# Splitting of K moved out of the state space stage, and B and C spread by one bf16 matmul of three parts

**Profile.** One profiled execution on the slowest core, in us unless ns is written; L12 is line 12 of the kernel. 1 busy time (PEld: TensorE's weight loads), 2 busy tenths in 40 slices (PEclk: granted clock), 3 DMA queues, 4 the chain that ended last, 5 costly groups with the idle time before them and its releaser, 6 DMA issues. The chain is left out here.

```text
span 524.7 us, 9212 instructions; the slowest of 8 cores (519.5 to 525.5 us)
## 1 busy us (share of the span) xinstructions
PE 479.9 (91%) x3156; PEld 338.3 (64%) x3156; DVE 346.9 (66%) x762; ACT 244.3 (47%) x469; POOL 148.9 (28%) x248
## 2 busy tenths in 40 slices
PE   8499998788999998799866899999999999997996
PEld 7256455567999997699855655545555554544876
DVE  6549999749999895312357967778787777511442
ACT  3267664133344444354449244456646544463321
POOL 9425566305778873000101001111111111110100
PEclk9559997899999999989897999999999999999899
DMA  6900001123331000598420054000550130000800
GB/s 132 311 12 1 1 0 49 33 81 111 115 97 45 1 2 0 138 235 188 126 53 2 0 121 110 1 0 2 112 119 1 25 95 2 2 2 1 236 6 9
DMA packets 21095, 33.79 MB, mean 64 GB/s; under 512 B 5657, under 2 KB 12878, under 8 KB 21050
## 3 DMA queue, kind: packets, MB, share of 16 engines
q1 hardware_dynamic: 20650, 32.37, 23.8%
q0 software_dynamic: 400, 0.84, 0.7%
HBM read 20.43 MB, written 0.11 MB: 39 GB/s over the span
## 5 line engine op out<-in xcount | busy, mean ns | idle before, releaser
L1897 ACT ACTIVATE cross_p<-cross_s_ps 125x896 f32<-125x896 f32 x96 | 88.2, 918 | 89.6 <-PE cross_s_ps L1816 89.6
L1943 DVE TENSOR_TENSOR cross_top<-cross_a_ps,cross_top 125x448 f32<-125x448 f32 x158 | 91.1, 618 | 33.9 <-PE cross_a_ps L1774 33.9
L1458 POOL TENSOR_TENSOR cross_ring<-cross_ring,cross_shift 125x224 f32<-125x224 f32 x87 | 63.9, 769 | 28.9 <-ACT cross_shift L1432 16.7
L1919 POOL COPY cross_v<-all_v 125x64 f32<-125x64 f32 x96 | 22.5, 237 | 169.3 <-PE cross_o_ps L1835 169.2
L1400 PE MATMUL cross_o_ps<-cross_ctx_n,cross_ring 125*112 125x129 f32 x384 | 57.1, 276 | 0.7 <-ACT cross_ring L1443 0.7
L1816 PE MATMUL cross_s_ps<-cross_s_x,keys_k_x 128*125 128x448 bf16 x192 | 56.4, 376 | 0.0
L1835 PE MATMUL cross_o_ps<-cross_p,cross_v 125*20 125x224 f32 x768 | 55.2, 360 | 0.7 <-ACT cross_p L1897 0.7
L1400 PEld LDWEIGHTS cross_o_ps<-cross_ctx_n,cross_ring 125*112 125x112 f32 x384 | 52.2, 176 | 3.7 <-ACT cross_ring L1443 1.4
L1365 PE MATMUL cross_s_ps<-cross_q,context_ctx_t 128*125 128x224 f32 x192 | 51.5, 358 | 1.3 <-PEq L31 1.1
L1816 PE MATMUL cross_s_ps<-cross_s_y,keys_k_y 128*125 128x448 bf16 x192 | 52.0, 352 | 0.0
L1774 PE MATMUL cross_a_ps<-cross_s_y,keys_k_y 128*125 128x448 bf16 x174 | 48.7, 357 | 0.8 <-DVE cross_s_y L1926 0.6
(11 more groups left out here) (322 smaller groups left out, 780.2 us busy)
## 6 DMA issues: line engine op xcount, KB each, us to landing
experts_w<-in_L_ffn_W SPq DMA_DIRECT2D x8, 512.0 KB, 8.0
context_ctx_t<-in_ctx_t SPq DMA_DIRECT2D x4, 750.0 KB, 10.9
cross_ctx_n<-in_ctx_n SPq DMA_DIRECT2D x4, 750.0 KB
keys_k_x<-all_k_hi SPq DMA_DIRECT2D x32, 93.8 KB
keys_k_x<-all_k_mid SPq DMA_DIRECT2D x32, 93.8 KB
cross_mask<-in_mask SPq DMA_DIRECT2D x4, 656.2 KB
keys_k_y<-all_hidden SPq DMA_DIRECT2D x4, 656.2 KB
experts_gu<-in_L_ffn_gate_up_w SPq DMA_DIRECT2D x4, 512.0 KB
```

Of the source, the lines that this page charges most:

```text
L1458: nc.gpsimd.tensor_tensor(ring[:, m % RING, :], ring[:, m % RING, :], shift[m // KT % 2][:, :], ALU.add).then_inc(shifted_p, 1)
L1897: nc.scalar.activation(p[m % NP][:, :, :], s_ps[0:KP, GU * (m % 2):GU * (m % 2) + GU, 0:GQ], ACT.Exp)\
L1943: nc.vector.tensor_tensor(top[n % 2][:, k, :], bank, top[n % 2][:, k, :], ALU.max)\
```

**Timings so far.**

| what | us |
|---|---|
| time, median of 3 (lowest to highest) | 528.06 (524.62 to 530.01) |
| the profiled execution, its own time | 528.02 |
| its span, core 7 | 525.5 |
| convolution of mamba, start of DVE's first operation to xc | 9.07 to 19.57 |
| first operation of the scan loop (DVE L1194) | 31.12 |
| last scan (DVE L1207) begins | 93.13 |
| last operation of mamba (DVE L1242) begins | 100.38 |
| first score of cross0 (PE L1365) | 109.77 |
| first gelu of experts0 (ACT L327) | 219.90 |
| last operation of experts0 (DVE L352) begins | 248.90 |

**Computes.**

```python
x = x + mamba(layernorm(x));  x = x + cross_attention_8_heads(layernorm(x), ctx_1024, mask)
x = x + gelu_experts(layernorm(x));  x = x + min_gru(layernorm(x))
x = x + cross_attention_32_heads(layernorm(x), ctx_1024);  x = x + silu_experts(layernorm(x))

# inside mamba, 56 steps, 256 channels, 16 states
x_dbl = x_conv @ x_proj_w.T;  dt_low, Bm, Cm = split(x_dbl, (64, 80))
dt = softplus(dt_low @ dt_proj_w.T + dt_proj_b)
h = exp(dt * A) * h + (exp(dt * A) - 1) / safe_A * Bt * xt
y = sum_over_states(h * Ct) + D * xt
# inside the second cross attention: K = ctx_1024 @ Wk + bk, V = ctx_1024 @ Wv, ctx 1500 long
```

**Change tried.** In mamba, units of K are only projected and read (by ACT, as float32 into one large tile); the split into three bf16 parts moves to experts0. V is read by ACT, one unit in every second round; four of its 12 units and two of the four folds of weights move into the lead of cross0. B and C are laid out three times over the partitions, in three bf16 parts of which each is what the former left over, and spread by one bf16 matmul instead of a float32 one. POOL makes the diagonals only after the convolution and with another operation, and no longer makes the 16 x 2048 selector. D * xt is summed by PE. The last product with C is DVE's. The last output matmul has the 224 real columns instead of 228.

```diff
+    SPLIT = (2, 4, 6, 8, 10, 12, 12, 12, 12)
...
                 router.gpsimd(pool)
+                for u in range(B * NKC):
+                    laid.lower_parts(pool, u)
...
+                laid.highest(act, 0)
                 norm.scalar(act, n, var_ps)
+                laid.highest(act, 1)
                 router.scalar(act)
...
+                    for u in range(SPLIT[e], SPLIT[e + 1]):
+                        laid.highest(act, u)
...
+                laid.remainder(dve, 0)
+                laid.remainder(dve, 1)
+                laid.keys.rows(ident)
                 dve.wait_ge(router.gates, 1)
                 for e in range(E):
+                    for u in range(SPLIT[e], SPLIT[e + 1]):
+                        laid.remainder(dve, u)
...
-        self.hi, self.mid, self.low = (r.sb(f"k_{n}", [D, B, S2], BF16) for n in ("hi", "mid", "low"))
+        self.k_all = r.sb("k_all", [D, B + 1, S2])
...
+    def high(self, b):
+
+        return self.k_all[:, b, :].bitcast(BF16)[:, 0:S2]
+
+    def middle(self, b):
+        return self.k_all[:, b, :].bitcast(BF16)[:, S2:2 * S2]
...
-    def tensor(self, pe, u):
+    def project_k(self, pe, u):
...
-        if self.last_use(self.v_ps, u):
-            pe.wait_ge(self.v_read, self.last_use(self.v_ps, u))
+    def project_v(self, pe, u, bank, read):
+
+        nc, (b, at) = self.nc, self.third(u)
+        if read:
+            pe.wait_ge(self.v_read, read)
+        t = 4 * (u % NKC)
         for n in range(4):
-            mm = nc.tensor.matmul(self.v_ps[u][0:KP, 128 * n:128 * n + 128], self.ctx_t[:, b, t + n, :],
+            mm = nc.tensor.matmul(bank[0:KP, 128 * n:128 * n + 128], self.ctx_t[:, b, t + n, :],
                                   self.w[:, 2, :], start=True, stop=True)
         mm.then_inc(self.v_mm, 1)
...
-    def middle(self, act, u):
-        b, at = self.third(u)
-        act.wait_ge(self.k_left, u + 1)
-        self.nc.scalar.activation(self.mid[:, b, at], self.k_rest[u % 3][:, :], ACT.Copy).then_inc(self.k_mid, 1)
-
-    def scalar(self, act, u):
+    def read_k(self, act, u):
         nc, (b, at) = self.nc, self.third(u)
         act.wait_ge(self.k_mm, u + 1)
-
-        if u >= 3:
-            act.wait_ge(self.k_left, u - 2)
-        nc.scalar.activation(self.k_f[u % 3][:, :], self.k_ps[u][:, 0:KC], ACT.Identity,
+        nc.scalar.activation(self.k_all[:, b + 1, at], self.k_ps[u][:, 0:KC], ACT.Identity,
                              bias=self.bias[:, 1:2]).then_inc(self.k_read, 1)
-        act.wait_ge(self.k_read, u + 1)
-        nc.scalar.activation(self.hi[:, b, at], self.k_f[u % 3][:, :], ACT.Copy).then_inc(self.k_high, 1)
-        if u >= 1:
-            self.middle(act, u - 1)
-
-    def last_middle(self, act):
-        self.middle(act, B * NKC - 1)
-
-    def vector(self, dve, u):
-        nc, (b, at) = self.nc, self.third(u)
-
-        dve.wait_ge(self.k_high, u + 1)
-        if u >= 3:
-            dve.wait_ge(self.k_done, u - 2)
-        nc.vector.tensor_tensor(self.k_rest[u % 3][:, :], self.k_f[u % 3][:, :], self.hi[:, b, at], ALU.subtract)\
-            .then_inc(self.k_left, 1)
-        dve.wait_ge(self.v_mm, u + 1)
+
+    def read_v(self, act, u, bank):
+        b, at = self.third(u)
         t = 4 * (u % NKC)
-        nc.vector.tensor_copy(self.v[:, b, t:t + 4, :], self.v_ps[u][0:KP, :].rearrange("p (t f) -> p t f", t=4))\
-            .then_inc(self.v_read, 1)
-
-    def gpsimd(self, pool, u):
-        b, at = self.third(u)
-        pool.wait_ge(self.k_mid, u + 1)
-        self.nc.gpsimd.tensor_tensor(self.low[:, b, at], self.k_rest[u % 3][:, :], self.mid[:, b, at], ALU.subtract)\
-            .then_inc(self.k_done, 1)
...
-                pe.wait_ge(loaded, 80)
+                pe.wait_ge(loaded, 64)
                 pe.wait_ge(xc_ready, 2)
-                for k, (w, rows) in enumerate(((w_low, R), (w_b, N), (w_c, N))):
-                    pe.wait_ge(proj_read, k + 1)
+                pe.wait_ge(proj_read, 1)
+                for u in range(2):
+                    mm = nc.tensor.matmul(p_ps[0][0:R, 0:PC], w_low[:, u, :], xc[:, u, :],
+                                          start=(u == 0), stop=(u == 1))
+                mm.then_inc(low_done, 1)
+                norm.keep_clock(bc_ps[0][:, 0, :], 3)
+                pe.wait_ge(low_read, 1)
+                for u in range(2):
+                    mm = nc.tensor.matmul(y_ps[u][:, 0:PC], w_dt[:, u, :], low[:, :], start=True, stop=True)
+                mm.then_inc(dt_proj, 1)
+
+                pe.wait_ge(rows_laid, 3)
+                pe.wait_ge(proj_read, 2)
+                for k in range(2):
                     for u in range(2):
-                        mm = nc.tensor.matmul(p_ps[k][0:rows, 0:PC], w[:, u, :], xc[:, u, :],
+                        mm = nc.tensor.matmul(p_ps[1][:, PC * k:PC * k + PC], w_rows[:, u, k, :], xc[:, u, :],
                                               start=(u == 0), stop=(u == 1))
-                    mm.then_inc(low_done, 1)
-                    if k == 1:
-                        pe.wait_ge(low_read, 1)
-                        for u in range(2):
-                            mm = nc.tensor.matmul(y_ps[u][:, 0:PC], w_dt[:, u, :], low[:, :], start=True, stop=True)
-                        mm.then_inc(dt_proj, 1)
-                pe.wait_ge(low_read, 3)
-                pe.wait_ge(proj_read, 4)
-                keys.tensor(pe, 0)
+                mm.then_inc(low_done, 1)
 
                 def spread(s):
 
                     if s >= 2:
                         pe.wait_ge(driven, s - 1)
                         pe.wait_ge(c_copied, s - 1)
-                    nc.tensor.matmul(bc_ps[s % 2][:, :, :].rearrange("p k n -> p (k n)"), pick[:, s, :],
-                                     bct[:, :, :].rearrange("p k n -> p (k n)"), start=True, stop=True)\
+                    nc.tensor.matmul(bc_ps[s % 2][:, :, :].rearrange("p k n -> p (k n)"),
+                                     sel[:, s:s + 1].broadcast_to([128, 128]),
+                                     bc[:, :, :].rearrange("p k n -> p (k n)"), start=True, stop=True)\
                         .then_inc(bc_ready, 1)
 
+                def skip_term():
+                    pe.wait_ge(dt_parts, 2)
+                    pe.wait_ge(spotted, 1)
+                    for u in range(2):
+                        nc.tensor.matmul(y_ps[u][:, 0:PC], diag_skip[:, u, :], xc[:, u, :], start=True, stop=False)
+
                 def sum_states(s):
 
                     if s % (N // 2) == 0:
-                        pe.wait_ge(spotted, 2 * s // N + 1)
-                    pe.wait_ge(outs, s + 1)
+                        pe.wait_ge(spotted, 1 + 2 * (2 * s // N + 1))
+                    if s < N - 1:
+                        pe.wait_ge(outs, s + 1)
+                    else:
+                        pe.wait_ge(last_out, 1)
                     for u in range(2):
-                        mm = nc.tensor.matmul(y_ps[u][:, 0:PC], diag[:, u, s, :], outp[s % NB][:, u, :],
-                                              start=(s == 0), stop=(s == N - 1))
-                    mm.then_inc(y_sums, 1)
-
-                pe.wait_ge(selectors, 4)
+                        nc.tensor.matmul(y_ps[u][:, 0:PC], diag[:, u, s, :], outp[s % NB][:, u, :],
+                                         start=False, stop=(s == N - 1)).then_inc(y_sums, 1)
+
+                pe.wait_ge(proj_read, 4)
+                keys.project_k(pe, 0)
+                pe.wait_ge(bc_parts, 4)
+                pe.wait_ge(sel_laid, 3)
                 spread(0)
                 spread(1)
-                keys.tensor(pe, 1)
-                pe.wait_ge(dt_parts, 2)
+                keys.project_k(pe, 1)
+                skip_term()
                 for s in range(N):
                     if s + 2 < N:
                         spread(s + 2)
                     if s + 2 < UNITS:
-                        keys.tensor(pe, s + 2)
-                    elif s in FOLDS:
-                        keys.fold(pe, FOLDS.index(s), p_ps)
-                    elif s == COUNT:
-                        keys.count(pe, p_ps)
+                        keys.project_k(pe, s + 2)
+                    if s % 2 == 0:
+                        keys.project_v(pe, s // 2, v_ps[s // 2], s // 2 - 1 if s >= 4 else 0)
+                    if s == COUNT:
+                        keys.count(pe, p_ps[1])
+                    elif s == FOLDS[0]:
+                        pe.wait_ge(keys.k_read, UNITS - 1)
+                        keys.fold(pe, 0, p_ps[0])
+                    elif s == FOLDS[1]:
+                        pe.wait_ge(keys.live, 2)
+                        keys.fold(pe, 1, p_ps[1])
                     if s >= 1:
                         sum_states(s - 1)
-                keys.fold(pe, 2, p_ps)
                 sum_states(N - 1)
-                keys.fold(pe, 3, p_ps)
+                pe.wait_ge(keys.fold_read, 1)
                 keys.spread_live(pe, p_ps[0])
```

(226 more changed lines are left out.)

74 lines of the change are left out of this document (30 added, 44 removed).

**Estimate beforehand.** The prediction took DVE to bound mamba where the change acts. From 528 us it took 21 off for mamba, then added 5 for cross0 and 6 for experts0: 518 us, 509 to 525 in 8 of 10 cases.

**After the run.** Before, 526.89 us (median of four runs, 524.62 to 530.01); after, 518.90 us (median of four, 509.76 to 533.41). In the profiled executions the spans of the eight cores went from 519.5 to 525.5 us down to 505.7 to 510.6 us.

The account below looks back on a forecast made before the run.

Parts of the forecast that it names:

- a gain of 21 us: Mamba, from convolution to tail: it was to end about 21 us sooner, part of which later stages give back.
- 11 us were to be lost: Cross0 and experts0: about 5 us returned in the first and about 6 us in the second.
- the convolution should lose about 6 us: Mamba's convolution: with POOL's 7.20 us of diagonals put behind it, it should shrink by some 6 us.
- The step from convolution to loop: Mamba's chain over dt: one projection and a joint pass fewer, three DVE operations more for B and C; 2 us less.
- the new round of 3.35 us: Mamba's scan loop: without K remainder and V copy, POOL's product still delays DVE's next state; round from 4.19 to near 3.35 us.
- about 10 us: Mamba's scan loop: shorter rounds, over 12 of them, with the mask additions hidden, save about 10 us.
- POOL's 1.50 us: Scan loop: the time of POOL's product, claimed still to stand in the way of DVE's next state.
- The 1.33 us: Scan loop: the part of DVE's 4.19 us round counted for the K remainder and the copy of V.
- the mask additions: Scan loop: DVE's additions of the mask, claimed to be hidden in the shorter rounds.
- A gain of 3 us: Mamba's tail: DVE's own last product and PE's sum of D * x were to save 3 us.
- 5 us were forecast: Cross0's lead: four units of V at 1.14 us and two folds near 1 us, PE and DVE almost full; 5 us lost.
- The three waits: Experts0: ACT's copies of units 3, 6 and 9 wait for DVE's remainders, holding gelu 2 to 4 us each, together about 6.

**Why the prediction was right, and where its steps were off.**

The forecast was 518 us, from 528, faster by over 1%. The direction was right and the time lies in the range of 509 to 525 us. That the median of 518.9 us is within 1 us of the forecast is luck: it lies between two runs of 510 and 512 us and two of 525 and 533. The ratio of 0.9695 is a gain of about 16 us and not 10. The sum came this near because terms on both sides were sized too small: up to the start of cross0 a gain of 21 us was forecast and 28 came in the mean over the cores, and in the two stages behind it 11 us were to be lost and about 13 were.

**Main cause.** The scan loop of mamba fell from 63.2 to 47.0 us, more than half of the 28; the diagonals, below, are most of the rest. Leaving the split of K out of the old kernel's loop, with nothing else changed, gave a loop of 52.8 us (51.9 us with ACT's copy gone too): 10.4 to 11.3 of the 16.2 us, on the same core. The old round was 4.19 us, nearly all DVE; without the split most rounds were 3.64 us, and there TensorE was full, with the float32 spread, K, V and the sums 3.64 us without a gap. The rest, to 2.74 us, came from less work on TensorE, as V moved out of every second round and the spread became cheaper. How it divides between the two is shown in part: with the bf16 matmul issued four times, 0.77 us where the float32 one took 0.96, the loop was 47.6 us on seven cores, so with V thinned the spread gave little. No run thins V alone or changes the spread alone. That VectorE no longer copies V gave the round nothing: with the copy still there and TensorE not yet behind, rounds without the split took 2.75 us.

**The diagonals.** That the convolution should lose about 6 us was right: 10.5 to 4.0 us. It was shown by itself: with one wait that puts POOL's diagonals behind the convolution, the old kernel's convolution took 4.0 us, the way to the loop 8.2 us instead of 11.5, and the spans fell by about 10 us. The step from convolution to loop was forecast 2 us shorter, for work left out, and was 3.7. With that one wait alone 3.3 came, so the forecast's reason was mostly not the one: the shorter convolution also shortened TensorE's pause, and its clock stayed up. The windows of the kernel before and after, core 0 (busy time and instructions of each engine, then the granted clock, DMA share, GB/s), and the first matmuls in each:

```profile
19.60:31.00 11.40, 10.89 (x30) 5.12 (x30) 1.45 (x3) 5.98 (x12) 0.00 (x0) 0.60 0.43 149
19.67 1.75 PE L981 MATMUL mamba_p_ps<-mamba_xc,mamba_w_low 128*64 128x228 f32 x4 [7.46 <-issue]
```

```profile
13.00:21.00 8.00, 5.36 (x24) 3.70 (x24) 3.90 (x7) 5.31 (x10) 7.01 (x7) 1.00 0.99 328
13.29 0.96 PE L968 MATMUL mamba_p_ps<-mamba_xc,mamba_w_low 128*64 128x228 f32 x4 [0.91 <-issue]
```

The clock granted was 0.60 of full, mostly the lower of its two levels (1.2 and 2.4 GHz), and is 1.00 now. The four matmuls that open this part took 1.75 us after a pause of 7.46 us and take 0.96 us after one of 0.91 us. On core 6 of the kernel before, the clock rose sooner (0.79 over 19.6 to 29 us, where core 0 had 0.51), and the step took 9.4 us instead of 11.5 with the same work.

**The round.** The step that failed most was the new round of 3.35 us, forecast from POOL's product of 1.50 us, and with it "about 10 us" for the loop, where 16.2 came. The mechanism was right for the new kernel, that DVE's next state is held until POOL's product ends: with the product cut to 8 of its 228 columns in each half the next state took 0.63 us, not up to 1.28, and the shortest rounds were 2.08 us. The size was off by 0.61 us. Of this 0.35 is that POOL's 1.50 us was taken over from the old trace, where the product was itself held up by DVE's remainder; alone it takes 1.15 us. The rest is not shown, but two readings of the old round were wrong. What held the next state there, at 1.17 us instead of 0.63, was POOL's low part of K and not the product, so this hold went with the split. And DVE was not without a gap: it stood 0.29 us a round for ACT's decays. The 1.33 us counted for the remainder of K and the copy of V are two durations that overlap; from start to start they take 1.17 us of the round. The forecast also hid the mask additions in the shorter rounds; they are not hidden, and the four rounds with one take 3.34 to 3.61 us instead of 2.74. That TensorE would be the next limit, at 3.64 us, was not in the forecast at all; its relief was in the change, and so it did not show.

The Trainium skill, in "SBUF — State Buffer", section "SBUF: two separate sides", describes a port pair that VectorE and GpSimd share as an exclusive lock held for a whole instruction, also by a VectorE operation with two SBUF inputs. The trace agrees, both ways: DVE's next state ends 0.49 us after POOL's product, and POOL's product takes 2.02 us beside a DVE addition of 0.90.

**The tail.** A gain of 3 us was forecast. The tail was 15.4 to 15.5 us before, at a granted clock of 0.91 on cores 0 and 7. After, it is 12.8 us on the three cores whose clock stayed at 1.00, 14.0 and 14.6 at 0.88, 14.9 and 15.0 at 0.79 and 0.80, and 16.1 at 0.69, on the slowest core. So 2.7 us came where TensorE kept its clock, and none on the core that sets the time; how much of the 2.7 is work left out and how much is clock, no run shows.

**cross0.** 5 us were forecast for two folds and four units of V in its lead, 3.0 came (109.7 to 112.7 us). No experiment takes this one apart; that TensorE had more room beside DVE than was counted is a guess.

**experts0.** The place and the mechanism were right, copies of ACT that stand before remainders which DVE has queued behind other waits; the size was about 10 us, not 6 (27.0 or 29.0 us before, 35.5 to 39.4 after). The three waits were 5.5, 4.4 and 3.5 us and not 2 to 4. With all remainders put ahead of DVE's sums and no work left out, the stage took 31.2 to 32.9 us, about half of the loss back. The rest goes with POOL's pace, which the forecast did not price: a cast and a subtraction, 2.07 us for most of the 12 units, release the remainders, and ACT still waits 7.5 us for them. No run takes POOL's part out, so this half is argued.

**What to carry to other kernels.**

Before work is moved off a full engine, add up the next two engines' rounds as well: here the limits stood at 4.19 us (VectorE), 3.64 (TensorE) and 2.74 (VectorE held by GpSimd), and without relief of TensorE the gain would have ended at the second. A duration read beside a neighbour that shares SBUF access is not the operation's own; look for the same operation with the neighbour idle before it goes into a sum. Work that is moved to a stage with idle engines keeps its order there: every operation that another in-order engine waits for must be issued before the waits of its own engine, not behind them.

**What the runs showed of the hardware.**

A small DVE operation can lose ten times its length to one POOL operation: 3.60 us for 0.34 us of work. The loss is not only DVE's, since a later start of POOL's 7.2 us took about 10 us off the whole kernel, 3.3 of them between convolution and loop, by TensorE's clock and the chain behind it. A stretch of the same work, from the last scan to the next stage's first score, took 12.8 us at a granted clock of 1.00 and 16.1 at 0.69 on two cores of one execution. Bf16 matmuls over 456 columns follow each other every 0.19 us (four in 0.77 us), the float32 ones of the same output, in two parts, take 0.96 us until the next begins. Three more bf16 ones a round cost the loop 0.6 us on seven cores, all of it ahead of the first scan, as DVE and POOL set the pace, and 1.9 us on the eighth, at a lower clock.
